# A fused scan and feed-forward kernel: ScalarE takes the next state's exponentials ahead of the gate and up copies

## The edit

In the slots of rounds 1 to 7 in which ScalarE copies gate or up tiles (slots 4, 5, 6, 10 and 11 for gates, 8, 9 and 13 for ups), the exponentials of state `j + 1` are now issued ahead of those copies instead of behind them. No instruction is added or removed. The Silu passes (slots 6 and 11) and the casts stay behind both. Round 8 has no exponentials, so nothing moves there.

```diff
                     if r == 1 and s == 4:
                         act.wait_ge(scales_set, 1)
-                    if ffn and s in GATES_AT:
-                        for p in GATES_AT[s]:
-                            gates(r - 1, p, ACT.Identity if scans else ACT.Silu)
-                    if ffn and s in UPS_AT:
-                        ups(r - 1, UPS_AT[s])
                     if j + 1 < NS * NU:
                         if s == NS - 1:
                             act.wait_ge(dt_set, 2 * r + 4)
                         if j == 0:
                             act.wait_ge(E_zero, 2)
                         exps(j + 1)
+                    if ffn and s in GATES_AT:
+                        for p in GATES_AT[s]:
+                            gates(r - 1, p, ACT.Identity if scans else ACT.Silu)
+                    if ffn and s in UPS_AT:
+                        ups(r - 1, UPS_AT[s])
                     if scans and ffn and s in (6, 11):
                         silus(r - 1, s // 11)
```

## What the kernel has to compute

```python
dt = softplus(dt_in @ dt_proj_w.T + dt_proj_b)
dA = exp(dt[..., None] * A)                       # per token, channel and state
dBx = dt[..., None] * B[:, :, None, :] * x[..., None]
# over the tokens:
h = dA_t * h + dBx_t
y = einsum('bdn,bn->bd', h, C_t)
...
x = layernorm(x + y + D * x)
h = silu(gate(x)) * up(x)
x = layernorm(x + down(h))
```

## Where the time went without the edit

| | before |
|---|---|
| time, median of 3 (lowest to highest) | 630.46 us (630.40 to 630.58) |
| the profiled execution's own time | 633.02 us |
| span of the profiled execution | 631.2 us |
| DVE busy | 529.5 us (84%) |
| PE busy | 511.0 us (81%) |
| POOL busy | 497.5 us (79%) |
| ACT busy | 447.2 us (71%) |
| mean granted TensorE clock | 0.915 of full speed |

### One profiled run, no edit

The page is one execution under the profiler, slowest core; times in us unless marked ns, Lnnn a source line. Parts: engine busy times, 40 slices in busy tenths (PEclk is TensorE's granted clock), DMA queues, the critical chain, the costliest instruction groups (busy, mean ns, idle before and its releaser), DMA issues.

```text
span 631.2 us, 10495 instructions
## 1 busy us (share of the span) xinstructions
PE 511.0 (81%) x3472; PEld 370.9 (59%) x3472; DVE 529.5 (84%) x591; ACT 447.2 (71%) x894; POOL 497.5 (79%) x452
## 2 busy tenths in 40 slices
PE   3456678988889797988889797988899788979995
PEld 1243546764568456764478555774578547754772
DVE  1678999998899898997899998997999999997112
ACT  5398857896488928996478938897578837892441
POOL 0897769887699986997779986998789998974162
PEclk8557569998999899997999999997999998999898
DMA  6977303110131012211032111211111101000000
GB/s 210 346 247 265 116 33 101 36 34 18 50 103 36 33 34 85 70 34 34 17 102 68 35 35 52 67 34 35 35 50 35 34 33 69 2 1 1 34 1 33
DMA packets 23062, 41.93 MB, mean 66 GB/s; under 512 B 3281, under 2 KB 7633, under 8 KB 23010
## 3 DMA queue, kind: packets, MB, share of 16 engines
q1 hardware_dynamic: 21920, 41.11, 19.7%
q10 hardware_dynamic: 1090, 0.17, 0.2%
HBM read 36.95 MB, written 4.33 MB: 65 GB/s over the span
## 4 chain that ended last, share of the span: by engine, by line
PE 39%; ACT 32%; POOL 10%; issue 9%; DVE 7%; DMA 2%; ACTq 0%; DVEq 0%; POOLq 0%
PE psF L329 17%; PE psF L381 13%; ACT psE L429 12%; PE psH L316 6%; POOL dBx L600 6%; ACT sg L485 3%; PE psF L337 3%; ACT sg L478 3%; ACT L429 3%; DVE acc L734 3%; ACT L485 2%; DVE h L720 2%; POOL hp L648 2%; ACT hp L500 2%; ACT acc L462 1%
## 5 line engine op out<-in xcount | busy, mean ns | idle before, releaser
L720 DVE TENSOR_TENSOR_SCAN h<-psE,dBx 128x1024 f32<-128x1024 f32 x128 | 292.1, 2282 | 18.5 <-issue 7.4
L600 POOL TENSOR_TENSOR dBx<-u_chan,Bb 128x1024 f32<-128x1024 f32 x127 | 299.8, 2361 | 1.4 <-DVE h L720 1.2
L429 ACT ACTIVATE psE<-dt_chan,A 128x255 f32<-128x255 f32 x512 | 212.5, 466 | 35.1 <-DVE h L720 34.8
L316 PE MATMUL psH<-ident,h 128*128 128x128 f32 x1024 | 157.6, 293 | 60.5 <-DVE acc L734 45.7
L734 DVE SCALAR_TENSOR_TENSOR acc<-psH,C_tok,acc 128x512 f32<-128x512 f32 x240 | 166.9, 736 | 17.8 <-PE psH L316 17.6
L316 PEld LDWEIGHTS psH<-ident,h 128*128 128x128 f32 x1024 | 122.2, 150 | 94.9 <-DVE h L720 69.1
L381 PE MATMUL psF<-wd,hp 128*128 128x512 f16 x448 | 110.2, 402 | 5.3 <-ACT dt_chan L451 3.5
L329 PE MATMUL psF<-xh,wg 128*128 128x256 f16 x448 | 104.3, 280 | 11.2 <-DVE xl L749 11.0
L329 PE MATMUL psF<-xh,wu 128*128 128x256 f16 x448 | 100.3, 273 | 13.2 <-DVE hf L763 12.7
L329 PE MATMUL psF<-xl,wg 128*128 128x256 f16 x448 | 104.2, 280 | 0.0
L329 PE MATMUL psF<-xl,wu 128*128 128x256 f16 x448 | 100.2, 273 | 0.0
(11 more groups left out here) (87 smaller groups left out, 444.2 us busy)
## 6 DMA issues: line engine op xcount, KB each, us to landing
Bb<-B_rows SPq DMA_DIRECT2D x64, 256.0 KB, 3.1
x_chan<-in_x_chan SPq DMA_DIRECT2D x8, 512.0 KB, 4.5
x_tok<-in_x SPq DMA_DIRECT2D x8, 512.0 KB, 5.2
out_y<-yb SPq DMA_DIRECT2D x16, 256.0 KB, 2.0
stage<-in_wg SPq DMA_DIRECT2D x2, 896.0 KB, 8.3
stage<-in_wu SPq DMA_DIRECT2D x2, 896.0 KB, 6.2
hp<-in_wg SPq DMA_DIRECT2D x2, 896.0 KB, 8.7
hp<-in_wu SPq DMA_DIRECT2D x2, 896.0 KB, 9.1
```

The lines of the kernel that those rows point to most:

```text
L316: last = nc.tensor.transpose(H[c][:, k * P:(k + 1) * P], h[:, j % 4, k, c * P:(c + 1) * P], ident[:])
L429: nc.scalar.activation(E[:, j % 2, k, 1:TU], dt_chan[:, q % 3, k, 1:TU], ACT.Exp, scale=A[:, k, n:n + 1]).then_inc(dA_ready, 1)
L600: nc.gpsimd.tensor_tensor(dBx[:, j % 4], u_chan[:, q % 2], Bb[:, j // 2 % 4, j % 2:j % 2 + 1, :].to_broadcast([P, KC, TU]), ALU.mult).then ...
L720: nc.vector.tensor_tensor_scan(h[:, j % 4].rearrange("p k t -> p (k t)"), E[:, j % 2].rearrange("p k t -> p (k t)"), dBx[:, j % 4].rearran ...
```

## On the chip

New time over old: 0.9951, so close to no change.

| | before | after |
|---|---|---|
| median (lowest to highest), 5 runs each | 630.58 us (630.40 to 632.07) | 627.99 us (626.17 to 628.24) |
| ratio, 95% interval | | 0.9951 (0.9931 to 0.9972) |
| same comparison again, 15 and 7 runs | 631.51 us | 629.27 us, ratio 0.9960 (0.9941 to 0.9979) |
| profiled execution: own time, span | 633.02 us, 631.2 us | 628.11 us, 626.3 us |

The reordering is worth 2.5 to 3.1 us by the two ratios; their intervals reach from 1.3 to 4.4 us. The two spans differ by 4.9 us, and part of that is no effect of the change. The scan of round 1, slot 8 started at 118.54 us before and at 117.19 us after, though the start of the kernel is the same; over all traces of this study that point lay between 115.57 and 118.47 us otherwise.

A forecast was written before the change was run, and what follows sets the result against it. VectorE was taken as the limit, GpSimd nearly as full, ScalarE slack except at slot 13. 4 x 0.1 plus 3 x 0.3 to 0.8 gave 1.3 to 2.8 us at most; about 1.2 expected, so 629.3 us, range 626.2 to 631.5.

The forecast's parts named there:

- slot 13 is the one place where ScalarE holds VectorE: Slot 13: exponentials behind Silu and two table loads end at 354.75, scan starts at 354.83 after 1.16 us idle; 0.8 us sooner.
- the gain is made in slot 10: Slot 10: ScalarE idles 0.26 and 0.91 us for gate tiles; exponentials first make its queue some 0.8 us shorter.
- the four rounds with carries: Slot 13's scan, where the unit has carries: GpSimd's dBx releases it at nearly the same moment, about 0.1 us gained each.
- the other three rounds: Casts before softplus and the down product also need GpSimd's last product, ending at 358.8; gain between 0.3 and 0.8 us.
- the late copies might hold the two banks: TensorE starts next tiles about 0.35 us later in each of seven rounds, unabsorbed: 632.9 us; chance of slower 0.16.

## Looking back

### Why the prediction came out as it did

The main cause of the gain is two slots in which ScalarE stood idle for gate tiles in front of work that was ready. In slot 10 of each round it waited 0.26 and 0.91 us for TensorE with the next exponentials queued behind the copies. With the exponentials first, everything behind them came 0.8 us sooner: Silu, its two table loads of 1.28 us and the exponentials that release slot 13's scan, where VectorE idled 1.16 us in each of seven rounds. With the new order in slots 10 and 11 alone the kernel took 0.9961 of the time before (0.9944 to 0.9978), and with it everywhere 0.9951 and 0.9960. With it in slot 10 alone it took 0.9979, and with it everywhere but in slot 10 it took 1.001.

The prediction was 629.3 us, a gain of 1.2 us, with a range of 626.2 to 631.5. The time was 627.99 us against 630.58 us, and 629.27 against 631.51 in a second comparison: within the range, with a gain about twice as large as forecast. Point by point:

- Forecast: slot 13 is the one place where ScalarE holds VectorE, and the exponentials arrive there 0.8 us sooner. Right. Its scan came 0.81 to 0.85 us sooner in every round, and its idle time fell from 1.16 to 0.32 us.
- Forecast: the gain is made in slot 10. Half right. With slot 10 alone the scan came only 0.45 us sooner, because in slot 11 the next gate copy then waited 0.32 us for its tile; with slot 11 as well it was the full 0.84 us.
- Forecast: in the four rounds with carries (1, 3, 5 and 7; a carry is the state that one unit hands to the next) GpSimd's dBx releases the scan at nearly the same moment, so they give 0.1 us each. This step failed. The profile named that dBx, with its carry addition, as releaser of the scan at 281.35, but it was the dBx of the next state. GpSimd makes dBx two states ahead, and the one that slot 13 needs had ended at 276.3. After the change the scan of that round started at 278.66, while the dBx and the carry addition the profile had named ran until 279.4. So all seven rounds gained at slot 13 alike.
- Forecast: in the other three rounds GpSimd's last product lets only 0.3 to 0.8 us through to the down product. Right in kind, and the size was even smaller: 0.09 and 0.21 us in rounds 2 and 4, and nothing in rounds 3 and 5, which have carries. With 2.1 us per round taken out of GpSimd's queue the same reordering moved the starts of the first five down products by 2.9 us instead of 0.9. Rounds 1, 6 and 7 were missed. Their down product starts 0.81 to 0.85 us sooner. In round 7 the gain stays, and in round 1 0.56 us of it; in round 6 the second down group waits for a low half from GpSimd, and it is lost.
- Forecast: the late copies might hold the two banks and make the kernel 2.5 us slower; this was named as the strongest way to the other side. They do hold the banks, but with the whole change it costs next to nothing. TensorE's idle time ahead of gate and up tiles that ended with a ScalarE copy, matmuls and weight loads counted together, rose from 0.7 to 5.3 us over the whole kernel; with the whole change the exponentials fill that time. With the new order in slot 10 alone TensorE began the gate tile of slot 11 9.08 us behind slot 8's scan instead of 8.81. That is 0.27 of the 0.32 us that ScalarE then waited in slot 11, and the main reason why slot 10 alone gave only half.
- TensorE's clock was not in the sum at all. In this pair of traces the five first down batches took 24.47 us before and 23.52 us after, 0.95 us less. Round 6 lost: the second down group waited 2.65 us instead of 1.71, and the clock fell behind it. The next 15 matmuls began 36.56 us behind slot 8's scan instead of 35.04. Round 8 won 1.3 us: ScalarE waited 2.24 us for the first gate tiles instead of 3.56.

These rows show the step on the carries. Before, GpSimd's carry addition for the dBx that slot 13 of round 3 reads, 5.0 us ahead of the scan at 281.35:

```profile
276.10 0.21 POOL L606 TENSOR_TENSOR dBx<-dBx,carry 128x4 f32<-128x4 f32 x1
```

After, slot 13's scan in that round, and GpSimd's dBx and carry addition for the next state:

```profile
278.66 2.29 DVE L720 TENSOR_TENSOR_SCAN h<-psE,dBx 128x1024 f32<-128x1024 f32 x1 [0.32 <-issue]
276.75 2.35 POOL L600 TENSOR_TENSOR dBx<-u_chan,Bb 128x1024 f32<-128x1024 f32 x1
279.18 0.21 POOL L606 TENSOR_TENSOR dBx<-dBx,carry 128x4 f32<-128x4 f32 x1
```

The forecast's own terms added up to 1.3 to 2.8 us, and 1.2 us lay just below them. That the measured gain lies inside them is in part luck: the rounds that were to carry it, 2, 4 and 6, gave 0.09 us, 0.21 us and nothing, while rounds 1 and 7, each put at 0.1 us, passed 0.81 and 0.85 us to the down product.

The sum over the first pair of traces, from slot 8 of round 1: the down products of rounds 1 to 5 start 0.94 us sooner, their first batches are 0.95 us shorter, and slots 1 to 8 give 0.11 us in each of five rounds: together 2.45 us. Round 6 costs 1.12 us. Round 7 and the rest give 2.22 us, 0.85 of it at slot 13. That makes 3.55 us, where the ratios say 2.5 to 3.1. An estimate of the clock's share in it, from the same traces: 0.95 us in the first batches and 1.32 us in round 8, less the 1.44 us that round 6 lost behind the start of its second down group, or some 0.8 us. This share is that of one pair of executions. The traced execution of the kernel before was one of its slowest (633.02 us, where one of 40 others took longer), and executions of one kernel differ in their mean granted clock by up to 0.02. What in TensorE's idle pattern sets the clock was not isolated.

TensorE's timeline of round 6, the second down group before:

```profile
508.20 1.94 PE L381 MATMUL psF<-wd,hp 128*128 128x512 f16 x7 [1.71 <-POOL hp L648]
509.97 1.04 PE L316 MATMUL psH<-ident,h 128*128 128x128 f32 x8
510.84 3.40 PE L381 MATMUL psF<-wd,hp 128*128 128x512 f16 x15
```

The same after:

```profile
504.48 2.58 PE L381 MATMUL psF<-wd,hp 128*128 128x512 f16 x7 [2.65 <-POOL hp L648]
506.85 1.91 PE L316 MATMUL psH<-ident,h 128*128 128x128 f32 x8
508.56 3.52 PE L381 MATMUL psF<-wd,hp 128*128 128x512 f16 x15
```

The same work takes longer behind the longer wait: 7 matmuls 2.58 us instead of 1.94, and 8 transposes 1.91 instead of 1.04.

### What to carry to other kernels

On an engine that runs in order, put work whose inputs are ready ahead of work that waits for another engine. The gain is not local: look behind the slot for the next place where this engine releases another (here three slots later, behind two table loads), and then for what else that place waits for, since a second full queue can keep much of it (here about half of 5.9 us did not reach the end). The work that is put back frees its buffers later: see whether the next slot then waits for them, as it did here with slot 10 moved alone. Before believing a releaser named at a wait for several semaphores, count which buffer the waiting instruction reads. If TensorE has short idle times, look at the granted clock behind each of them in more than one trace, since a wait moved by a microsecond can come with a clock drop at another place.

### What the runs showed of the hardware

The first down batch of a round, 14 matmuls, took 3.18 or 3.19 us in rounds 6 and 7 of all traces, and 3.7 to 6.1 us in rounds 1 to 5, where waits come before it and the granted clock was lower. The wait just ahead of it does not decide this alone: before the change the batch of round 3 waited 1.32 us and took 6.11 us, with slots 10 and 11 alone it waited 2.19 us and took 4.51 us, and in round 4 before the change it did not wait and took 3.75 us. Windows of the first down batch of round 3 before, of the second down group of round 6 and of the first gate tiles of round 8 (busy time and count of each engine, granted clock, DMA share, GB/s):

```profile
289.00:296.00 7.00, 6.75 (x22) 2.98 (x23) 2.59 (x3) 5.22 (x11) 7.00 (x5) 0.56 0.12 40
506.00:513.00 7.00, 5.21 (x28) 2.51 (x26) 6.72 (x9) 3.33 (x8) 6.84 (x9) 1.00 0.11 37
585.00:590.00 5.00, 5.00 (x32) 3.80 (x31) 0.77 (x4) 1.75 (x3) 0.74 (x2) 0.66 0.14 52
```

The same three places after:

```profile
287.00:293.00 6.00, 5.50 (x24) 2.74 (x24) 3.14 (x3) 5.47 (x11) 6.00 (x5) 0.72 0.14 46
504.00:512.00 8.00, 7.46 (x31) 4.12 (x32) 5.66 (x9) 1.67 (x4) 7.84 (x8) 0.79 0.13 31
581.40:585.40 4.00, 3.65 (x32) 3.02 (x32) 0.85 (x4) 2.00 (x3) 0.73 (x2) 1.00 0.17 66
```

The granted clock there was 0.56, 1.00 and 0.66 before, 0.72, 0.79 and 1.00 after: from the one trace to the other a stretch at half clock, 1.2 instead of 2.4 GHz, became shorter in the first place, appeared in the second and was gone in the third. At half clock 14 matmuls of 512 columns took 6.11 us, with 0.43 us from one start to the next, and at full clock 15 took 3.40 us, with 0.22 us from start to start. The Trainium skill, page "TensorE: Matmul & The Clock Gate", section "Wait — 56ns, not 53.3ns?", has 426.7 and 215.7 ns from start to start for 512 columns at the two levels. The traces agree with both; a row's busy time is longer than its starts alone, as it also holds the last matmul's own length.

A table load took 1.28 us in every row, and in the rounds the next function started 0.01 to 0.02 us behind it: a switch cost 1.3 us. The Trainium skill, page "ScalarE: Activation LUTs", section "What ACT_TABLE_LOAD costs", gives about 1283 ns for the load, which the trace confirms, and about 1380 ns of drain on top. Of the drain the trace shows nothing: exponentials of 1.68 us started at 341.79, the copies behind them ended at 344.23, the load started at 344.24 and Silu at 345.54. The measurement decides.
